# Low parts of FFN weight tiles on VectorE instead of GpSimd, and another order of exponentials and last norms

### What is the reference?

```python
x = _layernorm(x + attention(x))            # 16 heads of 128, causal softmax
x = _layernorm(x + xattn(ctx_512, x))       # top-30% mask of similarities, sigmoid, symmetrised, mixed with x
x = _layernorm(x + moe_ffn(x))              # 32 experts, D_FF 96, top 8, second four rerouted by similarity

# moe_ffn, for each expert:
gu = x @ wgu.T
g, u = jnp.split(gu, 2, axis=-1)
h = jax.nn.silu(g) * u
y = y + h @ wd.T * cw[:, None]              # cw: the expert's combine weight of each token
```

### What does the change do?

The low parts of weight tiles 6 to 23 are made by VectorE, behind its other work of the same block, and have a semaphore of their own (`wf_late_done`); tiles 0 to 5 stay with GpSimd. GpSimd loses the two waits that stood ahead of its subtractions in blocks 3 and 4. In the softmax, the exponential of the wide part runs first and waits for the wide mask alone; three top-k steps move from slot 56 to slot 57. In the last norm GpSimd takes the second tile of batch 2 from ScalarE.

```diff
--- before.py
+++ after.py
@@ -100,7 +100,7 @@
 
 TOPK_OF_SLOT = {n: 3 + n % 2 for n in range(3, 35)}
 TOPK_OF_SLOT.update({n: 2 if n < 47 or n == 50 else 3 for n in range(36, 57)})
-TOPK_OF_SLOT.update({35: 0, 36: 3, 42: 0, 43: 0, 45: 2, 46: 2})
+TOPK_OF_SLOT.update({56: 0, 57: 3, 35: 0, 36: 3, 42: 0, 43: 0, 45: 2, 46: 2})
 
 ACT_EXTRA = {
     (0, "mid"): [("proj_hi", 0)], (1, "end"): [("proj_hi", 1)], (2, "mid"): [("sims", 0)], (5, "end"): [("proj_hi", 2)], (6, "mid"): [("sims", 1)],
@@ -340,7 +340,7 @@
         combine_turned, combine_out, combine_in_dram = sem_each("combine_turned combine_out combine_in_dram")
         (wf_in,) = sem_each("wf_in", RAW_BUFS)
         (cw_in,) = sem_each("cw_in", CW_BUFS)
-        wf_hi_done, wf_lo_done = sem_each("wf_hi_done wf_lo_done")
+        wf_hi_done, wf_early_done, wf_late_done = sem_each("wf_hi_done wf_early_done wf_late_done")
         gate_done, up_done, silu_done, silu_c_done = sem_each("gate_done up_done silu_done silu_c_done")
         h_done, h_hi_done, h_lo_done, down_done = sem_each("h_done h_hi_done h_lo_done down_done")
         y_added, eps_added = sem_each("y_added eps_added")
@@ -456,6 +456,10 @@
             what, c = CTX_PROJ[n]
             return (cq_hi, ck_hl)[what][:, c * BLK:(c + 1) * BLK]
 
+        def split(i):
+
+            return (wf_early_done, i + 1) if i < EARLY else (wf_late_done, i - EARLY + 1)
+
         def wf_of(i):
             return wf[i if i < RESIDENT else i - RESIDENT]
 
@@ -487,7 +491,8 @@
                     sp.dma_start(xt_raw[:, d, :], x_t[:, d, c * BLK:(c + 1) * BLK]).then_inc(in_xt[d], 16)
 
             def load_wf(i):
-                wait(sp, wf_lo_done, i - RAW_BUFS + 1)
+                if i >= RAW_BUFS:
+                    sp.wait_ge(*split(i - RAW_BUFS))
                 sp.dma_start(wf_raw[i % RAW_BUFS][:], w_ffn[i]).then_inc(wf_in[i % RAW_BUFS], 16)
 
             def store_combine(c):
@@ -550,7 +555,7 @@
                 if i is not None and i >= EARLY + RAW_BUFS:
                     load_wf(i)
             for b in (1, 0, 2):
-                sp.wait_ge(y_done[b], 1)
+                sp.wait_ge(y_done[b], 1 if b == 1 else 2)
                 sp.dma_start(out[b * SEQ:(b + 1) * SEQ].rearrange("(t p) d -> p t d", p=P), batch_rows(xs, b)).then_inc(y_out[b], 16)
             for r in range(2):
                 t = TILES - 2 + r
@@ -599,7 +604,7 @@
             def ffn_lo(i):
                 pool.wait_ge(wf_hi_done, i + 1)
                 hi, lo = wf_of(i)
-                minus_hi(lo[:], wf_raw[i % RAW_BUFS][:], hi[:]).then_inc(wf_lo_done, 1)
+                minus_hi(lo[:], wf_raw[i % RAW_BUFS][:], hi[:]).then_inc(wf_early_done, 1)
 
             def scale(b):
 
@@ -730,23 +735,17 @@
                 pool.tensor_tensor(silu_c[n % 2][:, part], silu_g[n % 2][:, part], cw[n % CW_BUFS][:, part], ALU.mult).then_inc(silu_c_done, 1)
                 if n == 1:
                     piece_lo(*LAST_PIECE)
-                if n in (3, 4):
-                    run(POOL_AFTER[n])
-
-                    pool.wait_ge(*((shift_done[0], HALVES) if n == 3 else (normed_dve, HALVES)))
-                if n in SPLIT_BLOCK:
-                    ffn_lo(SPLIT_BLOCK[n])
-                if n not in (3, 4):
-                    run(POOL_AFTER.get(n, ()))
+                run(POOL_AFTER.get(n, ()))
             inverse_of(2, 0)
             pool.wait_ge(rstd_done[2], 1)
             part = slice(2, 4)
             link(pool.tensor_tensor(shift[:, part], mv[:, part, 0], rstd[:, part], ALU.mult))
             pool.tensor_scalar(shift[:, part], shift[:, part], -1.0, None, ALU.mult).then_inc(shift_done[2], 1)
             pool.wait_ge(h_lo_done, NBLOCKS)
-            for t in (0, 1):
-                ins = pool.tensor_scalar(xs[:, t, :], xs[:, t, :], mv[:, t, 0:1], rstd[:, t:t + 1], ALU.subtract, ALU.mult)
-            ins.then_inc(y_done[0], 1)
+            for t in (0, 1, 5):
+                if t == 5:
+                    pool.wait_ge(rstd_done[2], 2)
+                pool.tensor_scalar(xs[:, t, :], xs[:, t, :], mv[:, t, 0:1], rstd[:, t:t + 1], ALU.subtract, ALU.mult).then_inc(y_done[t // 2], 1)
 
         @block.scalar
         def _(act):
@@ -801,9 +800,9 @@
                 act.activation(batch_adj(b), sims[:, 2 * b * SEQ:2 * (b + 1) * SEQ], ACT.Tanh, scale=0.5 / 16).then_inc(tanh_done, 1)
 
             def exponent(n):
-                act.wait_ge(masked, 2 * n + 2)
                 wait(act, norm_done, 2 * n)
-                for j, part in enumerate((slice(0, P), slice(P, 3 * P))):
+                for j, part in ((1, slice(P, 3 * P)), (0, slice(0, P))):
+                    act.wait_ge(masked, 2 * n + (2, 1)[j])
                     act.activation(probs[:, part], s_neg[:, part], ACT.Exp, bias=row_min[:, j:j + 1], scale=-1.0,
                                    accum_out=row_sum[:, j:j + 1]).then_inc(exp_done, 1)
 
@@ -957,7 +956,7 @@
 
             def last_norm(b):
                 act.wait_ge(shift_done[2], b)
-                for t in (2 * b, 2 * b + 1):
+                for t in (2 * b, 2 * b + 1)[:2 if b in FIRST else 1]:
                     ins = act.activation(xs[:, t, :], xs[:, t, :], ACT.Identity, bias=shift[:, t:t + 1], scale=rstd[:, t:t + 1])
                 ins.then_inc(y_done[b], 1)
 
@@ -1229,6 +1228,11 @@
                 hi, lo = hidden_views(n)
                 minus_hi(lo, h_sb[n % 2][:, part], hi).then_inc(h_lo_done, 1)
 
+            def ffn_lo(i):
+                dve.wait_ge(wf_hi_done, i + 1)
+                hi, lo = wf_of(i)
+                minus_hi(lo[:], wf_raw[i % RAW_BUFS][:], hi[:]).then_inc(wf_late_done, 1)
+
             z_rest(ITEMS // 2 - 2)
             turned_rest(ITEMS - 1)
             hidden_product(0)
@@ -1242,6 +1246,8 @@
                 if n == NBLOCKS - 1:
                     hidden_rest(n - 1)
                 run(DVE_AFTER.get(n, ()))
+                if n in SPLIT_BLOCK:
+                    ffn_lo(SPLIT_BLOCK[n])
 
             def last_shift(b):
                 dve.wait_ge(rstd_done[2], b)
@@ -1440,7 +1446,7 @@
                 elif i == 0 and not up:
                     pe.wait_ge(x2t_lo_done, BATCH)
                 if not up:
-                    pe.wait_ge(wf_lo_done, i + 1)
+                    pe.wait_ge(*split(i))
                 if n >= 2:
                     pe.wait_ge(*((h_done, n - 1) if up else (silu_done, n - 1)))
                 elif n == 1:
```

### What does the profiler show before the change?

One profiled execution on the slowest core, in us unless ns is written; L12 is line 12 of the kernel. 1 busy time (PEld: TensorE's weight loads), 2 busy tenths in 40 slices (PEclk: granted clock), 3 DMA queues, 4 the chain that ended last, 5 costly groups with the idle time before them and its releaser, 6 DMA issues.

```text
span 518.1 us, 10381 instructions
## 1 busy us (share of the span) xinstructions
PE 507.3 (98%) x3372; PEld 457.0 (88%) x3372; DVE 354.8 (68%) x1025; ACT 308.4 (60%) x746; POOL 340.7 (66%) x396
## 2 busy tenths in 40 slices
PE   8999999999999999999999999999999999999995
PEld 6899899999999999999988988888788888888894
DVE  2678878889888887888896548564534444444466
ACT  5887778778777777786767554673223333322234
POOL 6866768778677887766769555988736464633324
PEclk9999999999999999999999999999999999999998
DMA  7742121133222211221210152342053333112012
GB/s 216 220 137 61 33 84 53 52 92 102 75 68 65 72 41 54 74 60 52 63 32 11 33 197 90 111 135 83 6 178 118 120 95 121 62 62 62 30 52 84
DMA packets 27382, 43.47 MB, mean 84 GB/s; under 512 B 4160, under 2 KB 11968, under 8 KB 27328
## 3 DMA queue, kind: packets, MB, share of 16 engines
q1 hardware_dynamic: 27328, 42.79, 27.4%
HBM read 41.60 MB, written 1.18 MB: 83 GB/s over the span
## 4 chain that ended last, share of the span: by engine, by line
PE 79%; POOL 8%; DVE 7%; issue 3%; ACT 2%; ACTq 0%; POOLq 0%; DVEq 0%
PE bank_f L1271 11%; PE bank_f L1273 11%; PE bank_f L1272 11%; PE bank_s L1271 5%; PE bank_a L1271 5%; PE bank_a L1273 5%; PE bank_a L1272 5%; PE bank_s L1273 4%; PE bank_s L1272 4%; PE bank_t L1405 3%; PE bank_z L1273 3%; PE bank_z L1272 3%; PE bank_z L1271 2%; PE bank_s L1392 2%; POOL wf_lo L580 2%
## 5 line engine op out<-in xcount | busy, mean ns | idle before, releaser
L730 POOL TENSOR_TENSOR silu_c<-silu_g,cw 128x512 f32<-128x512 f32 (+1 forms) x52 | 64.6, 1243 | 83.3 <-ACT silu_g L927 48.8
L974 DVE TENSOR_TENSOR h_lo<-h_sb,h_hi 128x512 fp32r<-128x512 f32 (+1 forms) x52 | 57.0, 1095 | 70.0 <-ACT h_hi L935 69.9
L596 POOL TENSOR_SCALAR probs_n<-probs,inv_sum,zero 128x128 f32<-128x128 f32 (+1 forms) x128 | 63.9, 509 | 54.0 <-DVE inv_sum L1013 52.5
L807 ACT ACTIVATE probs<-s_neg,row_min 128x128 f32<-128x128 f32 (+1 forms) x128 | 57.0, 447 | 43.9 <-DVE row_min L1007 43.9
L974 DVE TENSOR_TENSOR qk<-bank_f,qk 128x512 fp32r<-128x512 f32 x64 | 44.1, 690 | 12.4 <-ACT qk L776 12.4
L580 POOL TENSOR_TENSOR wf_lo<-wf_raw,wf_hi 128x768 fp32r<-128x768 f32 x24 | 47.9, 1995 | 1.3 <-DVE xs L1079 1.0
L776 ACT ACTIVATE qk<-bank_f 128x512 fp32r<-128x512 f32 x64 | 37.5, 586 | 18.8 <-PE bank_f L1273 18.6
L927 ACT ACTIVATE silu_g<-bank_s 128x512 f32<-128x512 f32 (+1 forms) x26 | 14.6, 563 | 52.3 <-PE bank_s L1273 52.3
L927 ACT ACTIVATE silu_g<-bank_f 128x512 f32<-128x512 f32 (+1 forms) x26 | 14.6, 563 | 47.9 <-PE bank_f L1273 47.9
L580 POOL TENSOR_TENSOR v_lo<-v_raw,v_hi 128x512 fp32r<-128x512 f32 x32 | 42.3, 1321 | 1.0 <-ACT v_hi L788 1.0
L935 ACT ACTIVATE h_hi<-h_sb 128x512 fp32r<-128x512 f32 (+1 forms) x52 | 30.8, 593 | 17.7 <-DVE h_sb L1224 17.7
(11 more groups left out here) (239 smaller groups left out, 1872.7 us busy)
## 6 DMA issues: line engine op xcount, KB each, us to landing
wf_raw<-w_ffn SPq DMA_DIRECT2D x24, 384.0 KB, 3.9
cw<-combine_dram SPq DMA_DIRECT2D x29, 192.0 KB, 2.9
raw_b<-w_qk SPq DMA_DIRECT2D x16, 256.0 KB, 2.8
raw_v<-w_v SPq DMA_DIRECT2D x16, 256.0 KB, 2.6
raw_o<-w_o SPq DMA_DIRECT2D x32, 128.0 KB, 2.2
raw_a<-w_qk SPq DMA_DIRECT2D x15, 256.0 KB, 2.6
cw<-combine_dram SPq DMA_DIRECT2D x30, 128.0 KB, 2.9
cw<-combine_dram SPq DMA_DIRECT2D x33, 64.0 KB, 2.6
```

The lines of the kernel that those rows point to most:

```text
L596: pool.tensor_scalar(dst[:, part], probs[:, part], inv_sum[:, j:j + 1], zero[:, 0:1], ALU.mult, ALU.add).then_inc(norm_done, 1)
L730: pool.tensor_tensor(silu_c[n % 2][:, part], silu_g[n % 2][:, part], cw[n % CW_BUFS][:, part], ALU.mult).then_inc(silu_c_done, 1)
L807: act.activation(probs[:, part], s_neg[:, part], ACT.Exp, bias=row_min[:, j:j + 1], scale=-1.0, accum_out=row_sum[:, j:j + 1]).then_inc(ex ...
L974: return dve.tensor_tensor(dst, src, hi.bitcast(F32), ALU.subtract)
```

### How long did it take before?

| | before |
|---|---|
| median of 3 runs | 520.05 us |
| profiled execution, its own time | 519.89 us |
| its span | 518.1 us |
| TensorE matmul busy | 507.3 us (98%) |
| TensorE weight load busy | 457.0 us (88%) |
| VectorE busy | 354.8 us (68%) |
| GpSimd busy | 340.7 us (66%) |
| ScalarE busy | 308.4 us (60%) |

### What happened to the run time?

The edit hardly moved the run time (-0.35%).

The changed kernel takes 518.42 us (median of 13 runs, 518.14 to 519.01); the kernel before took 520.36 us in the same runs (13 runs, 519.64 to 520.61). The ratio is 0.9965, 95% interval 0.9958 to 0.9972: 1.9 us faster, give or take 0.4.

What follows compares the result with a forecast made beforehand. The prediction took TensorE, busy for 98% of the span, to bound the kernel. Its terms summed as 0.6 + 0.3 + 0.2 = 1.1 us, so 520.05 becomes about 518.9 us, with a range of 517.4 to 520.5 us.

Steps and rivals of the forecast that it cites:

- Elsewhere in the attention TensorE has no wait to lose: Attention, apart from the wait for the first silu: TensorE has no wait to lose there, so nothing was counted.
- 0.6 us for the one-hots and 0.3 us for a product: FFN blocks 3 to 12, beside the second half's routing: TensorE's waits of 0.6 and 0.3 us could be given back.
- About 1.0 us for a subtraction on VectorE: Each moved 128x768 subtraction: about 1.0 us on VectorE, one and a half times a 128x512 one's 0.68; GpSimd needs about 1.85.
- GpSimd is late, and relieving it brings the products and one-hots earlier: Blocks 3 to 12: VectorE idled 1.98 us for silu_c before one product; with GpSimd relieved, products and one-hots come earlier.
- 0.2 us for the first silu: Softmax: starting the wide exponential before the narrow mask is done brings the first silu forward, saving TensorE's 0.2 us wait.
- The tail, 0 to 0.1 us: Behind the last matmul: GpSimd takes one batch 2 tile from ScalarE, the batch ready about as before, 0 to 0.1 us.
- The way to slower: VectorE stops for ScalarE's high part; hidden tile's low part late; TensorE stalls 0.1 to 0.2 us per block, 521.3 us.

### Why was the prediction right in its direction and too small in size?

The forecast was 518.9 us, a gain of 1.1 us; measured were 518.42 us and 1.9 us, inside the range of 517.4 to 520.5. That is luck in part, since the main cause is not one that was forecast. The start of the same matmul in the profiles before and after shows that TensorE gained 1.73 us, and more than half of it, 1.04 us, in the attention. Nearly all of that comes from three top-k steps that moved from slot 56 to slot 57 of the attention's 64: with those steps alone put back, TensorE lost 0.92 us in slots 56 to 59 and the kernel took 519.87 us. The 18 moved subtractions gave the other 0.69 us: with them put back on GpSimd, together with the two waits that GpSimd had in blocks 3 and 4, the kernel took 519.10 us.

**"Elsewhere in the attention TensorE has no wait to lose": this step failed.** The prediction counted nothing there but the first silu; 1.04 us were won. In slot 56 of the kernel before VectorE made the index arithmetic of the routing, then two top-k steps (0.86 us from the start of the first to that of the reciprocal), and only then the reciprocal of the row sums, on which GpSimd's normalisation and TensorE's transposes depend. TensorE therefore stood still for 0.33 us at the transposes of slot 56 and as long again in slot 57, since GpSimd's queue was late too, and lost 0.13 us more at an output projection behind them. The waits of TensorE of the kernel before had a row for it (0.3 us for the normalised probabilities, 2 times) and one for the projection (0.2 us), which the sum left out, and the first shows only half of the loss: a matmul's modelled end lies 0.16 us behind the start of its successor, so a stall of 0.33 us appears as 0.16 us of idle. The top-k steps did not figure in the prediction at all. The Trainium skill, Perfetto Trace Analysis, section "Tensor Engine Instruction (MATMUL, LD_WEIGHTS)", says that the profiler estimates a matmul's end from its size. This trace fits it: in an unbroken run the 512-column matmuls are shown with 0.39 or 0.40 us and those of 256 columns with 0.28 us, while their successors start 0.23 and 0.12 us after them.

**0.6 us for the one-hots and 0.3 us for a product: 0.9 us forecast, 0.69 us measured, but out of larger parts.** Both waits vanished, and they were worth more than their rows: by the starts of the same matmuls TensorE won 0.23 us at transposes of x for the routing, 0.81 us at the one-hots and 0.65 us at the last product that it had waited for. It lost 0.34 and 0.66 us in between, at down products that now wait for the low part of the hidden tile, which the sum did not have. That tile took 1.42 us (1.08 before) in one place and 1.78 us (0.87 before) in the other, both times beside silu_c of GpSimd, and in the second a weight subtraction of 1.43 us stood in front of it on VectorE. That the net came out near 0.9 us is luck.

**About 1.0 us for a subtraction on VectorE: right.** The mean was 1.04 us. Fifteen of the eighteen took 0.93 to 0.95 us; three took 1.43 to 1.72 us, each while GpSimd ran silu_c or another multiplication of 512 columns. The 1.85 us on GpSimd hold for ten of them only; the eight of every second block had taken 2.29 us there, but TensorE gained nothing from these.

**GpSimd is late, and relieving it brings the products and one-hots earlier: right for the products, not the reason for the wait on the one-hots.** The one-hots began late behind a product that waited for silu_c, and they took 1.65 instead of 0.68 us because GpSimd's subtraction ran beside them. With that one subtraction merely put later in GpSimd's queue, they began as late, took 0.68 us, and TensorE's wait for them vanished: the late start alone cost nothing here. Whether the longer one-hots would have cost anything had they begun early was not run. But silu_c came late instead, TensorE waited 1.7 us for products instead of 0.5 us, and the kernel took 519.93 us, slower than with the subtraction left in place (519.10 us).

**0.2 us for the first silu: wrong.** TensorE still waits 0.2 us for it. The last wide exponential did start earlier, but between it and the silu on ScalarE stand a copy of transposed probabilities, which waits for TensorE's transposes (it began 0.52 us behind their start, 0.56 us before the change), and a load of a function table of 1.28 us (ACT_TABLE_LOAD). With the exponentials alone put back in the old order TensorE lost 0.06 us net; the kernel took 519.01 us in 7 runs, whose interval overlaps that of the changed kernel.

**The tail, 0 to 0.1 us: right.** Batch 2 was ready 1.72 us earlier, and TensorE had come 1.73 us earlier.

**The way to slower** (VectorE stops at a subtraction whose high part is missing, and TensorE stalls in each of ten blocks) did not happen in that form. TensorE waited for the low part of a hidden tile twice, 0.7 us in all by the list of waits; both times the instruction that makes it was longer beside an instruction of GpSimd, and neither waited for a high part of a weight tile.

### What carries over to other kernels?

Where TensorE is busy for 98% of the span, look up the same matmul in two timelines: the distance shows where time was won, also where the list of waits shows half of it or nothing. On an engine that works in order, ask of each filler instruction what stands right behind it; two fillers ahead of a reciprocal, and a third beside what depends on it, cost TensorE more here (0.92 us) than eighteen subtractions on the wrong engine (0.7 us). Putting work later in a queue that is itself late moved the wait on in this kernel and made it longer; taking it out of that queue removed it, but put a new wait of 0.7 us behind VectorE.

### What did the runs show of the hardware?

VectorE and GpSimd hold each other up where an instruction of VectorE reads two operands from SBUF. In the timeline after, a subtraction of VectorE that took 0.94 or 0.95 us with GpSimd idle met silu_c:

```profile
331.45 1.28 POOL L735 TENSOR_TENSOR silu_c<-silu_g,cw 128x512 f32<-128x512 f32 x1 [1.57 <-ACT silu_g L926]
...
331.83 1.72 DVE L973 TENSOR_TENSOR wf_lo<-wf_raw,wf_hi 128x768 fp32r<-128x768 f32 x1
```

silu_c ends at 332.73 us and the subtraction at 333.55 us, 0.82 us behind it: nearly all of its own 0.95 us comes after the other's end, while GpSimd's took its usual 1.28 us. In the kernel before the one-hots did the same beside a subtraction of GpSimd that ended at 343.20 us:

```profile
342.10 1.65 DVE L1109 TENSOR_TENSOR onehot<-top_if,iota_e 128x512 f32<-128x512 f32 x1
```

They end at 343.75 us, 0.55 us later. GpSimd is held up in the same way: in the timeline after, its silu_c took 2.01 instead of 1.28 us beside a subtraction of VectorE that had begun before it and ended at 364.08 us:

```profile
362.65 1.43 DVE L973 TENSOR_TENSOR wf_lo<-wf_raw,wf_hi 128x768 fp32r<-128x768 f32 x1
...
363.22 2.01 POOL L735 TENSOR_TENSOR silu_c<-silu_g,cw 128x512 f32<-128x512 f32 x1
```

The Trainium skill, SBUF — State Buffer, section "SBUF: two separate sides", says that the pair of ports which these two engines share is a lock held for a whole instruction, not a split of bandwidth. The rows agree: the instruction that began second ended 0.82, 0.55 and 1.15 us behind the other, each 0.13 us less than the 0.95, 0.68 and 1.28 us that it takes alone. The product of VectorE that reads one operand from PSUM was not held up: it took 0.69 us beside the same subtraction of GpSimd (341.49 us before), as it does alone.
